# Relational edge stage of a four-layer graph network: the masks take their features from SBUF instead of PSUM

## The diff under test

The masks read the turned rows from `xT` in SBUF rather than from PSUM. For this, ScalarE's copy takes all 512 turned columns, rows and relation numbers, instead of the 256 of the relation numbers. TensorE may write the PSUM buffer again when ScalarE's copy is done, and no longer waits for the masks.

```diff
@@ def mask(p):   (VectorE)
                 for k in range(R):
-                    i = nc.vector.scalar_tensor_tensor(out=xm[:, p.w, k, :], in0=xT[:, p.w, 0:2 * P], scalar=float(k),
-                                                       in1=ps[:, TURN[p.w]:TURN[p.w] + 2 * P],
-                                                       op0=ALU.is_equal, op1=ALU.mult)
+                    i = nc.vector.scalar_tensor_tensor(out=xm[:, p.w, k, :], in0=xT[:, p.w, 2 * P:4 * P], scalar=float(k),
+                                                       in1=xT[:, p.w, 0:2 * P], op0=ALU.is_equal, op1=ALU.mult)
@@ def turn(p):   (TensorE)
                 if needed(p.q - 1):
-                    pe.wait_ge(E1["masked"].sem, E1["masked"].after(p.q - 1))
+                    pe.wait_ge(E1["txc"].sem, E1["txc"].after(p.q - 1))
@@ def turned_out(p):   (ScalarE)
-                nc.scalar.activation(xT[:, p.w, 0:2 * P], ps[:, TURN[p.w] + 2 * P:TURN[p.w] + 4 * P], ACT.Copy) \
+                nc.scalar.activation(xT[:, p.w, :], ps[:, TURN[p.w]:TURN[p.w] + 4 * P], ACT.Copy) \
                     .then_inc(E1["txc"].sem, 1)
```

## The computation

```python
def _L1_gnn_ref(x, weight, bias, edge_index, edge_type):
    src = edge_index[0]
    dst = edge_index[1]
    xw = jnp.einsum('ni,rio->rno', x, weight)
    msgs = jax.nn.relu(xw[edge_type, src] + bias)
    out = jax.ops.segment_sum(msgs, dst, num_segments=x.shape[0])
    return out
...
h = jnp.maximum(_layernorm(x, axis=-1), 0.0)
x = x + _L1_gnn_ref(h, L1_gnn_weight, L1_gnn_bias, edge_index, edge_type_8)
```

## The kernel as it stood

| | |
|---|---|
| time, median of 3 runs | 7248.68 us (7248.66 to 7253.97) |
| the profiled execution: its own time, its span | 7248.66 us, 7246.9 us |
| busy over the whole span: PE, DVE, ACT, POOL | 3460.2, 4887.1, 2860.8, 4935.2 us |
| busy in 2050 to 3150 us, which holds the relational edge stage: PE, DVE, ACT, POOL | 897.63, 894.73, 413.51, 808.55 of 1100 us |
| ScalarE's copy of the turned relation numbers, 128x256 (L1990) | 383 ns, x196 |
| ScalarE's relu of the messages, 128x256 (L1997) | 468 ns, x196 |

### Profiler output for the unedited kernel

The page is one execution under the profiler, slowest core; times in us unless marked ns, Lnnn a source line. Parts: engine busy times, 40 slices in busy tenths (PEclk is TensorE's granted clock), DMA queues, the critical chain, the costliest instruction groups (busy, mean ns, idle before and its releaser), DMA issues. The chain is left out here.

```text
span 7246.9 us, 107353 instructions
## 1 busy us (share of the span) xinstructions
PE 3460.2 (48%) x18429; PEld 2590.8 (36%) x18429; DVE 4887.1 (67%) x19215; ACT 2860.8 (39%) x7124; POOL 4935.2 (68%) x4572
## 2 busy tenths in 40 slices
PE   7655366556668888820027776001884333333000
PEld 1111255546667777720015555001663222222000
DVE  7999688876778888878867776223773455555544
ACT  0366211118863333346656665000331355554222
POOL 0377578884557777777767750777887677775677
PEclk9755599998989999965568888555997555555555
DMA  7488678779973333357779997223995333332443
GB/s 298 150 293 293 186 136 144 142 120 323 340 224 97 97 94 97 94 150 196 197 261 378 374 348 236 52 52 109 349 342 181 100 102 102 102 102 82 135 135 113
DMA packets 1168584, 1327.05 MB, mean 183 GB/s; under 512 B 231276, under 2 KB 968790, under 8 KB 1157939
## 3 DMA queue, kind: packets, MB, share of 16 engines
q1 hardware_dynamic: 961680, 1002.76, 42.6%
q0 software_dynamic: 206768, 323.00, 18.7%
HBM read 706.30 MB, written 646.54 MB: 187 GB/s over the span
## 5 line engine op out<-in xcount | busy, mean ns | idle before, releaser
L1807 PE MATMUL ps<-dense,w 128*128 128x256 f32 x3136 | 731.3, 386 | 146.1 <-DVE dense L1537 145.2
L555 POOL DMA_INDIRECT t_src<-tot,sidx x392 | 621.5, 1585 | 182.6 <-issue 90.2
L1807 PEld LDWEIGHTS ps<-dense,w 128*128 128x128 f32 x3136 | 581.6, 190 | 263.6 <-DVE dense L1537 162.3
L715 POOL DMA_INDIRECT dense<-t_y,ends_i x392 | 372.9, 951 | 329.4 <-ACTq L453 210.2
L1731 PE MATMUL ps<-oneh_c,oneh_p 128*128 128x395 f16 x1568 | 458.8, 430 | 279.4 <-DVE oneh_c L890 270.3
L785 ACT ACTIVATE estd<-emv,epsc 128x2 f32<-128x2 f32 (+1 forms) x588 | 174.1, 296 | 943.8 <-DVE emv L768 943.8
L678 POOL DMA_INDIRECT t_yacc<-dense,keyg x392 | 462.3, 1179 | 121.9 <-issue 117.3
L1537 DVE SCALAR_TENSOR_TENSOR dense<-xT,ps 128x256 f32<-128x256 f32 x1568 | 537.1, 415 | 4.5 <-ACT xT L1990 3.4
L653 POOL DMA_INDIRECT out_rows<-dense,keyi x392 | 392.1, 1000 | 182.9 <-DVE dense L1713 108.8
L715 POOL DMA_INDIRECT dense<-t_xs,ends_i x392 | 378.3, 965 | 152.2 <-issue 130.4
L1207 POOL DMA_INDIRECT dense<-out_rows,ends_i x392 | 394.7, 1007 | 121.6 <-issue 121.0
(11 more groups left out here) (323 smaller groups left out, 11842.4 us busy)
## 6 DMA issues: line engine op xcount, KB each, us to landing
dense<-t_xs SPq DMA_DIRECT2D x78, 1320.0 KB
dense<-in_x SPq DMA_DIRECT2D x156, 640.0 KB
t_xs<-dense SPq DMA_DIRECT2D x98, 528.0 KB
t_xs<-hb SPq DMA_DIRECT2D x78, 660.0 KB
t_src<-dense SPq DMA_DIRECT2D x99, 512.0 KB, 6.3
t_sum<-dense SPq DMA_DIRECT2D x98, 512.0 KB
t_src<-dense SPq DMA_DIRECT2D x78, 640.0 KB
dense<-t_src SPq DMA_DIRECT2D x78, 640.0 KB
```

The lines of the kernel that those rows point to most:

```text
L555: gp.indirect_dma_start(t_src, bass.IndirectOffsetOnAxis(ap=sidx[:, p.k, c:c + 1], axis=0), tot[:, p.k, c, :], None, compute_op=ALU.add).t ...
L715: gp.indirect_dma_start(rows[:, p.k, c, :], None, table, bass.IndirectOffsetOnAxis(ap=index[:, p.q * 2 + c:p.q * 2 + c + 1], axis=0)) \
L1807: i = nc.tensor.matmul(ps[:, o:o + 2 * P], w1[:, k, :], xm[:, p.w, k, :], start=(k == 0), stop=(k == R - 1))
```

## Timing with the edit

New time over old: 1.0054, so slower.

The changed kernel takes 7295.73 us (median of 3, 7288.95 to 7296.6), against 7248.68: a ratio of 1.0054 with a 95% interval of 1.0040 to 1.0068, so 29 to 49 us slower.

A forecast was written before the change was run, and what follows sets the result against it. The prediction took GpSimd's back-to-back gathers and scatters to bound the relational edge stage, with no slack; engine time changed nothing, and contention with two-SBUF-operand masks added 50 us, giving 7298 us, range 7250 to 7345.

The forecast's parts named there:

- GpSimd sets the pace of the stage, so engine time elsewhere hides: Relational edge stage: GpSimd's calls and gaps make 5.15 us per pair; by engine time alone nothing changes.
- The masks keep their pace: VectorE's eight masks per pair: about the same 0.34 us between starts; 0.1 us more per pair would fit its slack.
- The forecast's 0.34 us between their starts: Spacing the prediction gave for VectorE's eight masks per pair, 2.74 us for 8.
- TensorE's earlier turn of the next pair helps nobody: Relational edge stage: TensorE may turn the next pair earlier, with no gain in time.
- A product of two SBUF operands holds up GpSimd's call: From a later stage's gathers, 1.20 instead of 0.955 us beside such a product: about 170 ns per call meeting one.
- The sum: 784 calls, 34 to 90 ns each, 50 us taken: GpSimd calls beside masks covering 53% of a pair: 27 to 70 us extra, taken as 50 us, 0.26 per pair.
- The forecast's way of being wrong: GpSimd's calls fall into step with the masks, meet hardly any; time stays about 7250 us; chance 0.17 within 0.2%.

## Looking back

### Why the prediction was right, and where its sum was off

The main cause of the measured outcome: with the turned rows in SBUF each of VectorE's eight masks per pair has two SBUF operands, and an indirect DMA call of GpSimd that starts while such a mask runs takes up to about 0.25 us longer. GpSimd's calls are back to back, so the extra goes straight into the time. The mean gather grew from 977 to 1076 ns and the mean scatter from 997 to 1005 ns; two of each per pair make 0.214 us, times 196 pairs 42 us, and the stage's length from first to last gather grew by 38.8 us (993.3 to 1032.1). With TensorE's old wait put back and nothing else, the gathers stayed at 1057 ns and the stage at 1024.9 us. With one operand of every mask put back to PSUM as well, whichever of the two, and the wide copy kept, the gathers were at 977 ns and the stage at 992.8 or 992.6 us.

**GpSimd sets the pace of the stage, so engine time elsewhere hides.** Right. Its pair period was four calls and four gaps of 0.30 us; with only ScalarE's copy widened from 256 to 512 columns (383 to 597 ns) the kernel took 7248.05 us, ratio 0.9996 (0.9987 to 1.0006).

**The masks keep their pace.** Right: eight start-to-end in 2.77 us after against 2.74 before, 419 against 415 ns each. VectorE's wait for gathered rows grew from 84.1 to 111.5 us in 900. (The forecast's 0.34 us between their starts was an eighth of 2.74 us; since the last mask runs for 0.42 us, the starts lie (2.74 - 0.42) / 7 = 0.33 us apart. Its sum doesn't use this figure.)

**TensorE's earlier turn of the next pair helps nobody.** It brought no gain. With the old wait put back the kernel took 7285.68 us, ratio 1.0045 (1.0028 to 1.0062), against 1.0054 (1.0040 to 1.0068) with the early release; whether it costs a few us is open.

**A product of two SBUF operands holds up GpSimd's call.** Right, and this was the step that carried the forecast. The forecast drew it from a small hint: in a later stage of the kernel before, one gather in a timeline took 1.20 us beside such a product, where the calls of the other gather line took 0.955 on average. The whole of that trace bears the hint out: of the line's 392 gathers, the 116 that start 0.04 to 0.33 us into a product take 1.13 us on average, the other 276 take 0.955. Putting only half of the masks on two SBUF operands lengthened, of a pair's two gathers, just the one that starts among them: 1.118 and 0.982 us for a pair's two gathers with the first four masks, 0.991 and 1.095 us with the last four. This agrees with the Trainium skill, "SBUF — State Buffer", section "Who interferes with whom", which has such VectorE instructions contend with GpSimd instructions that read SBUF, through a read interface that the two share. What GpSimd reads at the start of a call no run here showed.

**The sum: 784 calls, 34 to 90 ns each, 50 us taken.** This term was too large: the stage gave 39 us. The forecast let every call meet a mask by chance, with 53% of the time covered, and priced a meeting at 65 to 170 ns. The 170 was worked out from the later stage, the 65 from no row, and 50 us over 784 calls made it 64 ns a call, or 0.12 us a meeting. In the trace after, 339 of the 670 calls of 900 us start within a train of masks, which is 51%, but not by chance: 139 of 167 first gathers and all 167 second ones, 33 of 168 first scatters and none of the second. A meeting cost 0.16 us for a first gather (1.151 against 0.989), 0.06 for a second (1.029 against 0.970 before) and 0.07 for a first scatter (1.071 against 1.00 outside the masks). That is 0.10 us on average, and this price is what was mis-sized. That the share came out was luck. The forecast's way of being wrong was that GpSimd's calls fall into step with the masks and miss them; they do keep step with them, and the gathers meet them.

The forecast of 7298 us lies closer to the measured 7295.73 than the sum deserves. The two profiled spans differ by 45.5 us (7246.9 and 7292.4): 38.8 from the stage, and 6.9 by which it started later, in code that is the same. By the ratio of all the runs, 1.0054, the kernel lost 39 us.

### What to carry to other kernels

Before moving a VectorE operand from PSUM to SBUF, look at whether GpSimd issues indirect DMAs back to back beside it: one PSUM operand in a two-operand instruction kept the calls at full pace, and the copy to SBUF gained nothing. When two engines disturb each other, look in the timeline at where the one's calls start against the other's instructions; a coverage average gives the order of size, but the software pipeline fixes which calls meet. And measure by the length of the edited stage when the effect is half a per cent: in the kernel before and the two with one PSUM operand in every mask it agreed within 0.7 us, one trace each, where the times of a single kernel spread over as much as 23 us (7243.05 to 7265.97, with only the copy widened).

### What the runs showed of the hardware

A call is held up to a fixed point of the mask beside which it starts, not until the train is over. First gathers of three pairs in the changed kernel's timeline:

```profile
2600.39 2.77 DVE L1537 SCALAR_TENSOR_TENSOR dense<-xT 128x256 f32<-128x256 f32 x8
...
2600.53 1.16 POOL L715 DMA_INDIRECT dense<-t_xs,typ_i  x1 [0.30 <-issue]
```

```profile
2820.96 2.77 DVE L1537 SCALAR_TENSOR_TENSOR dense<-xT 128x256 f32<-128x256 f32 x8
...
2821.01 1.24 POOL L715 DMA_INDIRECT dense<-t_xs,typ_i  x1 [0.30 <-issue]
```

```profile
2659.58 2.77 DVE L1537 SCALAR_TENSOR_TENSOR dense<-xT 128x256 f32<-128x256 f32 x8
...
2659.78 1.09 POOL L715 DMA_INDIRECT dense<-t_xs,typ_i  x1 [0.30 <-issue]
```

Gathers that start 0.05, 0.14 and 0.20 us into the train take 1.24, 1.16 and 1.09 us: all end 1.29 to 1.30 us after the train began. That is the 0.99 us of a first gather that isn't delayed, and 0.30 us. So the delay is what is missing to 0.30 us after the mask's start, at most about 0.25 us, while the mask itself runs for 0.43 us. A gather that started 0.30 us into the train took 0.99 us again.

A hundredth of a microsecond in the start decides which of the two pays. Another pair of the changed kernel:

```profile
2788.84 2.84 DVE L1537 SCALAR_TENSOR_TENSOR dense<-xT 128x256 f32<-128x256 f32 x8
...
2788.88 0.99 POOL L715 DMA_INDIRECT dense<-t_xs,typ_i  x1 [0.30 <-issue]
```

This gather starts 0.04 us into the train and isn't delayed; instead the train takes 2.84 us and not 2.77, all of it in its first mask (0.50 instead of 0.43 us). All first gathers of 2200 to 3100 us that start within the first 0.04 us of the train are like this one, here and in the kernel with TensorE's old wait, and all that start 0.05 us into it are delayed. Gathers that start 0.03 us or more ahead of the train leave both as they are. In the kernel before, gathers at 0.04 and 0.05 us into the train took 0.99 us and the first mask its 0.42. What the two engines do at these instants no run shows.

A delayed first gather moves the second one against the masks: with all eight masks on two SBUF operands it mostly starts 0.24 us into a mask and takes 1.02 us, with only the last four mostly 0.11 us into it and takes 1.14. With only the first four the first gather keeps its whole delay. So either half of the masks cost four fifths of what all of them did (25.5 of 31.6 us of stage, with TensorE's old wait in all three).
